# Expert layer regrouped into 48 expert tiles, routing moved into the attention loop, two thirds of the expert weights copied to bf16 in DRAM meanwhile

## The chip, the cores and the metric

The kernel runs on the eight NeuronCores of one Trainium2 chip, one sequence of 2048 tokens per core, every core with all the weights. The cores don't exchange data. The time is that of the slowest core, in microseconds on the device. A profile is one execution of the program recorded by the hardware profiler; all rows here are from core 2, the slowest one of that execution.

## The reference

One transformer layer on x, 8 sequences of 2048 tokens by 1024 features:

```
x = x + delta_net(layernorm(x)) @ Wout
x = x + moe(layernorm(x))

delta_net: 16 heads of 64; Q, K, V = h@Wq, h@Wk, h@Wv; beta = sigmoid(h@Wbeta + b); K normalised per head
           for each token:  err = v - W k;  W += beta * err k^T;  o = W q
moe:       logits = h @ Wg.T + bg                      16 experts
           two largest logits, softmax over the two -> weights cw
           gate, up = h @ Wgu[e] + bgu[e]               1024 -> 2 x 1024, even columns gate, odd columns up
           gate = min(gate, 7); up = clip(up, -7, 7)
           y_e  = ((up + 1) * gate * sigmoid(1.702 * gate)) @ Wd[e] + bd[e]
           out  = sum over the two experts of cw * y_e
```

All weights are inputs in fp32; the kernel multiplies in bf16. Only two of 16 experts are needed for a token: 4096 pairs of token and expert per core, 256 per expert on average.

## The kernel before, in words

Tokens lie in 16 tiles of 128. `x_sb` holds all of x in fp32 in SBUF, 4 KB per tile and partition. Each of the five engine programs (`sp_prog`, `pool_prog`, `pe_prog`, `dve_prog`, `act_prog`) is a fixed order of instructions; semaphores tie them together. There are five stages.

Attention is a software pipeline of iterations i = -1 .. 16, each with eleven steps s. In iteration i the engines project tile i+1 (q, k, v, beta: L559, L566, L574), build the triangular inverse of tile i by squaring (L453, L461, L475) and run the state recurrence and output projection of tile i-1 (`state_read`, `solve`, `state_write_and_out`, L609). `h_transpose` (L436) turns the normalised tile; POOL copies 64 of its columns (L349), which `beta_proj` waits for. All of PSUM's eight banks are in use; `state_read`, `solve` and the outputs share bank BX. The attention weights are loaded with a cast from fp32 to bf16 by POOL's queue, x by SP's.

Routing follows when the last residual has been added. It goes by pairs of tiles: normalise (L948), transpose, logits (L687), the two largest by comparisons and sums of 16 columns, weights by an exponential, and the place of each pair of token and expert by a matmul with a triangle of ones (L696, L699). Each expert owns 512 places. The normalised tile is written to `h2d` in DRAM by SP's queue (L301), token ids are scattered to `idl` by POOL (L383), a thin zero write of `idl` stands ahead (L287). Two buffers hold a normalised tile until it is written. POOL issues the first five expert loads as soon as attention has ended.

The expert loop runs over 16 experts of four blocks of 128 places each, always all four. Per expert, the weights come as three loads with a cast of 4 MB fp32 to 2 MB bf16: gate (`gbuf`, two buffers, L366), up (`ubuf`, one buffer, L374), down (`wdbuf`, two buffers, L369). POOL gathers the tokens' rows from `h2d` (L406) and TensorE transposes them into `hfe`. Gate and up: each 128x128 block of weights is stationary while all 512 tokens pass, 64 matmuls each, interleaved (L724, L726). Bias, clipping and the gate function run on DVE and ACT (L1040 to L1049, L1218, L1222). Down: tokens are stationary, 512 weight columns pass, and a matmul of one row adds the bias (L742, L747). Each block leaves PSUM through one of two `outst` buffers (L1058, L1228), written to `oed` in DRAM by SP (L324); the next use of a buffer waits for that write.

The combine takes the tiles in order: for each of two slots POOL gathers the rows of `oed` (L426) into one of two buffers and DVE multiplies by the weight and adds to x (L1065); SP writes four tiles at a time.

What orders the work around the change: POOL's queue carries all cast loads and all indirect transfers in the order of issue, SP's queue the plain ones; both use the same 16 DMA engines. `load_gd(e + 1)` waits for the matmuls that free its buffers.

## Time and profile before

| | us |
|---|---|
| median of 3 executions | 1898.74 (1897.21 to 1999.35) |
| the profiled execution | 1890.96 |
| its slowest core, first to last instruction | 1889.4 |
| the cores' spans | 1857.5 to 1889.4 |
| TensorE busy | 1331.6 (70%) |
| VectorE busy | 852.5 (45%) |
| ScalarE busy | 529.7 (28%) |
| POOL busy | 223.0 (12%) |
| read from HBM, written | 252.02 MB, 29.41 MB |

Busy time is the union of an engine's instructions; matmuls overlap, so the mean duration of one is longer than the distance from one to the next. The granted clock is the share of TensorE's full clock that it was given in a stretch. A DMA's time to landing runs from its issue to its last byte. In the chain of waits each piece is the work, or the wait, on which the next depended; a wait put down to "another core or an unknown queue" is a DMA whose issue the profile couldn't name.

### The profile page before, as it was taken

Reading aid. Unit: us, or ns where it says so; the run is one execution under the profiler, and the core shown is the slowest. Engines: PE = TensorE matmul, PEld = TensorE weight load, DVE = VectorE, ACT = ScalarE, POOL = GpSimd, SP = SyncE. Lnnn points to the kernel's source line nnn. Section 1 sums busy time; section 2 is a strip of 40 time slices with the busy share of each in tenths; the row PEclk is TensorE's granted clock in tenths of the full one; section 3 lists DMA queues with packets and bytes.
Section 4 is the critical chain, followed back from the end, with each engine's and each line's share of the span. In section 5 each row is a group of like instructions: output and inputs, shape, how many; then the busy total and the mean of one; then the engine's idle time right before and its main releaser. Section 6 shows DMA issues by size and latency. Waiting matters only on the chain.

```text
span 1889.4 us, 39908 instructions; the slowest of 8 cores (1857.5 to 1889.4 us)
## 1 busy us (share of the span) xinstructions
PE 1331.6 (70%) x16304; PEld 732.1 (39%) x16304; DVE 852.5 (45%) x1832; ACT 529.7 (28%) x1025; POOL 223.0 (12%) x262
## 2 busy tenths in 40 slices
PE   3788888888888601216778978889888889889300
PEld 1555656665565401213333433334333334334100
DVE  2456565655666313643334433344433344434333
ACT  1445545554554301211112221122221122222000
POOL 1010010001001000221011110111110111110132
PEclk8789999999999755557889988899988999989755
DMA  9700000000000195332867778887778787773254
GB/s 174 185 3 3 3 3 3 3 3 3 3 3 3 19 167 72 34 23 45 154 138 139 140 145 157 155 143 135 147 154 158 151 145 143 142 153 71 64 164 150
DMA packets 46192, 174.86 MB, mean 93 GB/s; under 512 B 18880, under 2 KB 18880, under 8 KB 39360
## 3 DMA queue, kind: packets, MB, share of 16 engines
q0 software_dynamic: 17056, 134.35, 39.6%
q1 hardware_dynamic: 28960, 37.95, 7.8%
q8 instruction: 136, 2.23, 0.5%
q14 instruction: 40, 0.33, 0.1%
HBM read 252.02 MB, written 29.41 MB: 149 GB/s over the span
## 4 chain that ended last, share of the span: by engine, by line
PE 54%; DMA 21%; DVE 12%; ACT 5%; another core or an unknown queue 4%; issue 3%; POOL 1%; DVEq 0%; POOLq 0%; SPq 0%
DMA oed<-outst 13%; PE pb L724 12%; PE pb L726 12%; PE pb L742 8%; PE pb L566 5%; DMA hblk<-oed,dst_i 4%; PE pb L574 3%; DMA wq_sb<-wq 2%; PE pb L609 2%; PE pb L453 2%; PE pb L436 2%; PE pb L475 1%; PE pb L461 1%; DVE x_sb L1065 1%
## 5 line engine op out<-in xcount | busy, mean ns | idle before, releaser
L724 PE MATMUL pb<-hfe,gbuf 128*128 128x512 bf16 x1024 | 389.6, 380 | 0.9 <-DVE hfe L1026 0.9
L726 PE MATMUL pb<-hfe,ubuf 128*128 128x512 bf16 x1024 | 389.5, 380 | 0.0
L742 PE MATMUL pb<-wdbuf,gated 128*128 128x512 bf16 x1024 | 259.5, 411 | 129.8 <-DVE outst L1058 120.2
L742 PEld LDWEIGHTS pb<-wdbuf,gated 128*128 128x128 bf16 x1024 | 102.5, 104 | 265.6 <-issue 176.0
L1058 DVE CAST outst<-pb 128x512 bf16<-128x512 f32 x64 | 44.3, 692 | 336.6 <-DMA oed<-outst 209.5
L1218 ACT ACTIVATE sg<-g 128x512 bf16<-128x512 bf16 x128 | 80.6, 629 | 343.1 <-DVE g L1040 334.1
L1228 ACT ACTIVATE outst<-pb 128x512 bf16<-128x512 f32 x64 | 38.2, 597 | 401.2 <-DMA oed<-outst 216.3
L724 PEld LDWEIGHTS pb<-hfe,gbuf 128*128 128x128 bf16 x1024 | 100.4, 98 | 127.2 <-issue 8.8
L726 PEld LDWEIGHTS pb<-hfe,ubuf 128*128 128x128 bf16 x1024 | 100.4, 98 | 119.5 <-issue 1.1
L808 DVE TENSOR_TENSOR tt<-pb,tt 128x512 bf16<-128x512 f32 x160 | 110.1, 688 | 62.8 <-PE pb L475 62.3
L1091 ACT ACTIVATE mm<-pb 128x512 bf16<-128x512 f32 x160 | 95.3, 596 | 148.6 <-PE pb L453 148.0
L1040 DVE TENSOR_SCALAR g<-pb,bgug 128x512 bf16<-128x512 f32 x128 | 96.2, 751 | 86.3 <-PE pb L724 85.1
L352 POOL TENSOR_TENSOR tt<-mt,idrep 128x512 bf16<-128x512 bf16 x32 | 36.9, 1154 | 527.7 <-DVE mt L862 527.7
L406 POOL DMA_INDIRECT hblk<-h2d,eix_i x64 | 66.8, 1043 | 238.4 <-DMA eix_i<-idl 200.9
L1043 DVE TENSOR_TENSOR g<-g,sg 128x512 bf16<-128x512 bf16 x128 | 54.6, 426 | 89.0 <-ACT sg L1218 86.9
L1049 DVE SCALAR_TENSOR_TENSOR gated<-u,g 128x512 bf16<-128x512 bf16 x128 | 88.7, 693 | 4.5 <-DVE u L1045 0.2
L436 PE MATMUL pb<-id_bf,h_stage 128*128 128x128 bf16 x64 | 8.1, 306 | 116.3 <-DVE h_stage L948 116.3
L566 PE MATMUL pb<-wk_sb,hft 128*128 128x512 bf16 x256 | 80.8, 474 | 8.5 <-DMA wk_sb<-wk 7.9
L1222 ACT ACTIVATE u<-pb,bguu 128x512 bf16<-128x512 f32 x128 | 85.7, 670 | 0.0
L566 PE MATMUL pb<-wv_sb,hft 128*128 128x512 bf16 x256 | 63.8, 394 | 26.0 <-DVE ktok L838 18.7
L453 PE MATMUL pb<-mm,mt 64*64 64x64 bf16 x2560 | 75.5, 197 | 5.7 <-ACT mm L1091 4.8
L1094 ACT ACTIVATE mt<-pb 128x512 bf16<-128x512 f32 x128 | 76.8, 600 | 0.2
(162 smaller groups left out, 1817.9 us busy)
## 6 DMA issues: line engine op xcount, KB each, us to landing
gbuf<-wgate POOLq DMA_DIRECT2D x16, 2048.0 KB, 27.6
wdbuf<-wd POOLq DMA_DIRECT2D x16, 2048.0 KB, 14.1
ubuf<-wup POOLq DMA_DIRECT2D x16, 2048.0 KB, 16.1
...
out<-x_sb SPq DMA_DIRECT2D x4, 2048.0 KB, 7.5
...
wk_sb<-wk POOLq DMA_DIRECT2D x1, 2048.0 KB, 18.1
wv_sb<-wv POOLq DMA_DIRECT2D x1, 2048.0 KB, 31.3
```

The source lines that it names most:

```text
L453: mm = pe.matmul(psum[BA][HALF[r], js], cur_t[HALF[r], js], cur[HALF[r], js], start=(j == 0), stop=(j == 7))
L566: mm = pe.matmul(psum[bank][:, :], hft[t % 2][:, dc, 64 * g:64 * g + 128], w[:, dc, g * 512:(g + 1) * 512], start=(dc == 0), stop=(dc == N ...
L724: mg = pe.matmul(psum[j % 2][:, :], gbuf_t[sl][:, dc, j * 128:(j + 1) * 128], hfe_t[sl][:, dc, :], start=(dc == 0), stop=(dc == NC8 - 1))
L726: mu = pe.matmul(psum[2 + j % 2][:, :], ubuf_t[:, dc, j * 128:(j + 1) * 128], hfe_t[sl][:, dc, :], start=(dc == 0), stop=(dc == NC8 - 1))
L742: pe.matmul(psum[4 + dh][:, :], gated[:, fc * CAP + s * 128:fc * CAP + s * 128 + 128], wdbuf_t[sl][:, fc, dh * 512:(dh + 1) * 512], start= ...
L808: ve.tensor_tensor(out=acc, in0=psum[BC][:, :], in1=acc, op=ALU.add)._wait_ge(s_Tm, lvl(t, k, sub) + 1).then_inc(s_Te, 1)
L1040: ve.tensor_scalar(out=g1_scr[pj], in0=psum[pj][:, :], scalar1=bgug_col[sl][:, j:j + 1], scalar2=7.0, op0=ALU.add, op1=ALU.min)._wait_ge(s ...
L1049: ve.scalar_tensor_tensor(out=gated[:, j * CAP:(j + 1) * CAP], in0=u1_scr[pj], scalar=1.0, in1=g1_scr[pj], op0=ALU.add, op1=ALU.mult)._wai ...
L1091: ac.activation(out=mm_[sub][k % 2], in_=psum[BA][:, :], func=AF.Copy)._wait_ge(s_sqa, lvl(t, k, sub) + 1).then_inc(s_ea, 1)
L1094: ac.activation(out=mt_[sub][k % 2], in_=psum[BB][:, :], func=AF.Copy)._wait_ge(s_sqb, lvl4(t, k, sub) + 1).then_inc(s_eb, 1)
L1218: ac.activation(out=s_scr[pj], in_=g1_scr[pj], func=AF.Sigmoid, scale=1.702)._wait_ge(s_g1, n + 1).then_inc(s_sg, 1)
L1222: ac.activation(out=u1_scr[pj], in_=psum[2 + pj][:, :], func=AF.Identity, bias=bguu_col[sl][:, j:j + 1])._wait_ge(s_up, n + 1).then_inc(s_ ...
```

## The change

Routing moves into the attention loop, which gets two more iterations (i to 18). In iteration i, tile i-2 is normalised by `bn_stats` (also used now for the first normalisation, instead of a sum on DVE and squares on ACT), transposed through bank BX, and its logits taken; tile i-3 gets its two largest (`max` of 8), weights, running counts per expert and places. The down bias, weighted per token, is a matmul into BX and is added to x there (`bias_down`, `add_bias`). Each expert has a region of 2048 places in `idl`, so no pair is dropped. Tiles 0 to 9 of x are spilled to DRAM (`xsp`) once done and read back at the end of the loop; their SBUF holds expert weights from then on.

From the first tile's projection on, POOL issues two DMAs per expert from DRAM to DRAM that cast up and down weights to bf16 (`precast`, 32 in all). Gate weights stay fp32.

After the last tile, DVE works out how many tiles of 128 each expert needs, and which expert each of 48 tiles belongs to; tiles beyond the needed ones belong to the last expert. The loop takes the 48 tiles in three streams (0..15, 47..32, 16..31) in turn, each stream with weight buffers of its own. A tile's weights are fetched by indirect DMAs whose row numbers are raised by 1,000,000 times `NPC` or 1 where the stream's previous tile has the same expert; they exceed the bound given, and such rows are skipped. Gate and up are computed with 128 tokens passing each weight block, the down projection as before but without its bias row. The combine gathers into 32 buffers. The input arrays are laid out to match (`wgu` in rows of 2048, gate and up biases in one array).

```diff
-CAP = 512
-SLT = 4
+NSP = 10
+NTL = 48
+REG = 2048
+NPC = 4
+BIG = 1.0e6
...
-    oed_d = nc.dram_tensor("oed", [E * CAP, D], BF16, kind="Internal").ap()
+    oed_d = nc.dram_tensor("oed", [NTL * 128, D], BF16, kind="Internal").ap()
+    xsp_d = nc.dram_tensor("xsp", [NSP * 128, D], F32, kind="Internal").ap()
+    wsu_d = nc.dram_tensor("wsu", [E * 128, NC8 * D], BF16, kind="Internal").ap()
+    wsd_d = nc.dram_tensor("wsd", [E * 128, NC8 * D], BF16, kind="Internal").ap()
...
+        def stream_of(n):
+
+            return n % 3, n // 3, (n // 3, NTL - 1 - n // 3, NTL // 3 + n // 3)[n % 3]
...
+            for t in range(NT + 1):
+                if t < NT:
+                    sp.wait_ge(s_rsv, 5 * t + 5)
+                    sp.dma_start(out=h2d_d[t * 128:(t + 1) * 128, :], in_=h2b[t % 2]).then_inc(d_h2[t % 2], 16)
+                if 1 <= t <= NSP:
+                    sp.wait_ge(s_bx, 2 * t)
+                    sp.dma_start(out=xsp_d[(t - 1) * 128:t * 128, :], in_=xs(t - 1)).then_inc(d_sp, 16)
...
+            for n in range(NTL):
+                tile = stream_of(n)[2]
+                sp.wait_ge(s_de[0], n + 1)
+                sp.wait_ge(s_de[1], n + 1)
+                sp.dma_start(out=oed_d[tile * 128:(tile + 1) * 128, :], in_=outst[n % 4]).then_inc(d_oe[n % 4], 16)
+                if n == NTL - 2:
+                    sp.wait_ge(s_dn, NTL - 2)
+                    for t in range(NSP):
+                        sp.dma_start(out=x_back[t], in_=xsp_d[t * 128:(t + 1) * 128, :]).then_inc(d_xb, 16)
...
+            def precast(e):
+                rows = slice(e * 128, (e + 1) * 128)
+                gp.dma_start(out=wsd_d[rows, :].rearrange("p (c w) -> p c w", w=D), in_=wd_d[e]
+                             ).then_inc(d_pc, 16)
+                gp.dma_start(out=wsu_d[rows, :].rearrange("p (c w) -> p c w", w=D), in_=wup2_d[e]
+                             ).then_inc(d_pc, 16)
...
+            done_e = 0
+            for i in range(-1, NT + 3):
+                f = i + 1
+                if f < NT:
+                    gp.tensor_copy(hft[f % 2][:, :, 128:192], hft[f % 2][:, :, 0:64]
+                                   )._wait_ge(s_hTe, f + 1).then_inc(s_hA, 1)
+                    while done_e < min(E, (4 * (f + 1)) // 3):
+                        precast(done_e)
+                        done_e += 1
+                    for sub in range(2):
+                        gp.tensor_tensor(out=tt_[f % 2][sub], in0=mt_[sub][0], in1=idrep, op=ALU.add
+                                         )._wait_ge(s_Mt, 4 * f + 2 * sub + 2).then_inc(s_T0, 1)
+                if i == 3:
+                    gp.wait_ge(d_pre, 16)
+                    gp.wait_ge(s_pay, 2)
+                if i >= 3:
+                    scatter_ids(i - 3)
+                if i == NT - 3:
+                    gp.wait_ge(d_sp, 16 * NSP)
+                    load_gu(1, E - 1)
+                if i == NT - 2:
+                    gp.wait_ge(s_q, 2 * NT)
+                    load_gu(0, 0)
+                    load_dn(0, 0)
+                if i == NT - 1:
+                    gp.wait_ge(s_gr, 4 * NT)
+                    load_dn(1, E - 1)
...
+            def gather_gu(n):
+                st_, _, tile = stream_of(n)
+                for q in range(NPC):
+                    gp.indirect_dma_start(
+                        out=gu_w[st_][:, 2048 * q:2048 * (q + 1)], out_offset=None, in_=wgu_d,
+                        in_offset=IndirectOffsetOnAxis(ap=wpi_i[:, tile * NPC + q:tile * NPC + q + 1], axis=0),
+                        bounds_check=last_piece, oob_is_err=False).then_inc(d_gu[st_], 16)
+                gp.indirect_dma_start(
+                    out=gu_w[st_][:, NC8 * D:16 * D], out_offset=None, in_=wsu_d,
+                    in_offset=IndirectOffsetOnAxis(ap=wdi_i[:, tile:tile + 1], axis=0),
+                    bounds_check=last_row, oob_is_err=False).then_inc(d_gu[st_], 16)
+                if n >= 3:
+                    gp.wait_ge(s_g1, 8 * (n - 3) + 8)
+                    gp.wait_ge(s_u1, 8 * (n - 3) + 8)
+                gp.indirect_dma_start(
+                    out=bias_f[st_], out_offset=None, in_=bgu_d,
+                    in_offset=IndirectOffsetOnAxis(ap=wdi_i[:, tile:tile + 1], axis=0),
+                    bounds_check=last_row, oob_is_err=False).then_inc(d_gu[st_], 16)
+            def gather_dn(n):
+                st_, _, tile = stream_of(n)
+                gp.indirect_dma_start(
+                    out=dn_w[st_], out_offset=None, in_=wsd_d,
+                    in_offset=IndirectOffsetOnAxis(ap=wdi_i[:, tile:tile + 1], axis=0),
+                    bounds_check=last_row, oob_is_err=False).then_inc(d_dn[st_], 16)
+            def gather_h(n):
+                tile = stream_of(n)[2]
+                gp.indirect_dma_start(
+                    out=hblk[n % 4], out_offset=None, in_=h2d_d,
+                    in_offset=IndirectOffsetOnAxis(ap=ids_i[:, tile:tile + 1], axis=0)).then_inc(d_h[n % 4], 16)
+            gp.wait_ge(s_ix, IX_RID)
+            gp.wait_ge(d_ids, 16 * 2 * NT)
+            gp.indirect_dma_start(
+                out=idg[0:NTL, :], out_offset=None, in_=idl_d.rearrange("(a b) c -> a (b c)", b=128),
+                in_offset=IndirectOffsetOnAxis(ap=rid_i[0:NTL, 0:1], axis=0)).then_inc(d_idg, 16)
+            for i in range(2):
+                gp.wait_ge(d_h2[i], 16 * NT // 2)
+            gp.wait_ge(s_ids, 1)
+            for n in range(3):
+                gather_h(n)
+            gp.wait_ge(d_pc, 16 * 2 * E)
+            gp.wait_ge(s_ix, IX_W)
+            gather_gu(2)
+            gather_dn(2)
+            gather_h(3)
+            for n in range(NTL):
+                if n + 3 < NTL:
+                    gp.wait_ge(s_up, 2 * n + 2)
+                    gather_gu(n + 3)
+                if 1 <= n < NTL - 2:
+                    gp.wait_ge(s_dn, n)
+                    gather_dn(n + 2)
+                if n + 4 < NTL:
+                    gp.wait_ge(s_xp, n + 1)
+                    gather_h(n + 4)
+            gp.wait_ge(s_slot, 1)
+            for i in range(4):
+                gp.wait_ge(d_oe[i], 16 * NTL // 4)
+            for j in range(NT):
+                t = (j + NSP) % NT
+                for slot in range(2):
+                    gp.indirect_dma_start(
+                        out=y_in[2 * j + slot], out_offset=None, in_=oed_d,
+                        in_offset=IndirectOffsetOnAxis(ap=slot_i[:, 2 * t + slot:2 * t + slot + 1], axis=0)
+                    ).then_inc(d_y[j], 16)
...
                 pe.wait_ge(s_oe, c)
+                if sub == 0 and t >= 1:
+                    pe.wait_ge(s_lc, t - 1)
+                    pe.wait_ge(s_bx, max(2 * (t - 2), 0))
...
+            def r_transpose(t):
+                pe.wait_ge(s_oe, min(2 * (t + 2), 2 * NT))
+                if t >= 2:
+                    pe.wait_ge(s_bx, 2 * t - 2)
+                transpose8(BX, h2b[t % 2], s_rsv, 5 * t + 5, s_h2T)
...
+            def bias_down(t, nh):
+                if nh == 0:
+                    if t == 0:
+                        pe.wait_ge(d_bd, 16)
+                    if t < NT - 1:
+                        pe.wait_ge(s_lc, t + 2)
+                    pe.wait_ge(s_tv, tv(t, 14))
+                    pe.wait_ge(s_cwe, t + 1)
+                else:
+                    pe.wait_ge(s_bx, 2 * t + 1)
+                pe.matmul(psum[BX][:, :], cwT[0:E, :], bd_sb[0:E, nh * 512:(nh + 1) * 512],
+                          start=True, stop=True).then_inc(s_bdm, 1)
...
+                    if 2 <= i <= NT + 1 and s == 7:
+                        r_transpose(i - 2)
+                    if 2 <= i <= NT + 2 and s == 8:
+                        r_logits_prefix(i)
+                    if 3 <= i <= NT + 2 and s in (9, 10):
+                        bias_down(i - 3, s - 9)
...
+            def gate_up(n, h):
+                st_, r, _ = stream_of(n)
+                if h == 0:
+                    pe.wait_ge(s_xe, n + 1)
+                    pe.wait_ge(d_gu[st_], 16 * 6 * (r + 1) if st_ == 2 else 16 * (2 + 6 * r))
+                if n >= 1:
+                    pe.wait_ge(s_g1, 8 * (n - 1) + 4 * h + 4)
+                    pe.wait_ge(s_u1, 8 * (n - 1) + 4 * h + 4)
+                for f in range(4):
+                    for dc in range(NC8):
+                        w0 = dc * D + (4 * h + f) * 128
+                        rhs = hxT[n % 2][:, dc * 128:(dc + 1) * 128]
+                        first, last = (f == 0 and dc == 0), (f == 3 and dc == NC8 - 1)
+                        mg = pe.matmul(psum[2 * h][:, f * 128:(f + 1) * 128], gu_w[st_][:, w0:w0 + 128], rhs,
+                                       start=first, stop=last)
+                        mu = pe.matmul(psum[2 * h + 1][:, f * 128:(f + 1) * 128],
+                                       gu_w[st_][:, NC8 * D + w0:NC8 * D + w0 + 128], rhs, start=first, stop=last)
+                mg.then_inc(s_g, 1)
+                mu.then_inc(s_up, 1)
+            def down(n):
+                st_, r, _ = stream_of(n)
+                pe.wait_ge(s_gated, 2 * n + 2)
+                pe.wait_ge(d_dn[st_], 16 * (r + 1))
+                pe.wait_ge(s_de[0], n)
+                pe.wait_ge(s_de[1], n)
+                for fc in range(NC8):
+                    for dh in range(2):
+                        mm = pe.matmul(psum[4 + dh][:, :], gated[n % 2][:, fc * 128:(fc + 1) * 128],
+                                       dn_w[st_][:, fc * D + dh * 512:fc * D + (dh + 1) * 512],
+                                       start=(fc == 0), stop=(fc == NC8 - 1))
+                mm.then_inc(s_dn, 1)
+            x_transpose(0)
+            for n in range(NTL):
+                gate_up(n, 0)
+                if n >= 1:
+                    down(n - 1)
+                if n + 1 < NTL:
+                    x_transpose(n + 1)
+                gate_up(n, 1)
+            down(NTL - 1)
...
+            def r_norm(t):
+                ve.tensor_scalar(out=ln2[:, 15:16], in0=ln2[:, 12:13], scalar1=ln2[:, 14:15], scalar2=None,
+                                 op0=ALU.mult)._wait_ge(s_rsa, 2 * t + 2).then_inc(s_rsv, 1)
+                if t >= 2:
+                    ve.wait_ge(d_h2[t % 2], 16 * (t // 2))
+                    ve.wait_ge(s_h2T, t - 1)
+                ve.tensor_scalar(out=h2b[t % 2], in0=xs(t), scalar1=ln2[:, 14:15], scalar2=ln2[:, 15:16],
+                                 op0=ALU.mult, op1=ALU.subtract
+                                 )._wait_ge(s_rsv, 5 * t + 4).then_inc(s_rsv, 1)
...
+            def add_bias(t, nh):
+                half = xs(t)[:, nh * 512:(nh + 1) * 512]
+                ve.tensor_tensor(out=half, in0=psum[BX][:, :], in1=half, op=ALU.add
+                                 )._wait_ge(s_bdm, 2 * t + nh + 1).then_inc(s_bx, 1)
...
+                    if 2 <= i <= NT + 1:
+                        if s == 0:
+                            r_stats(i - 2)
+                        elif s == 1:
+                            r_aggr(i - 2)
+                        elif s == 4:
+                            r_norm(i - 2)
+                        elif s == 8:
+                            r_logits(i - 2)
+                    if 3 <= i <= NT + 2:
+                        if s == 0:
+                            top_max(i - 3)
+                        elif s == 1:
+                            top_masks(i - 3)
+                        elif s == 2:
+                            top_second(i - 3)
+                        elif s == 3:
+                            top_weights(i - 3)
+                        elif s == 5:
+                            top_mix(i - 3)
+                        elif s == 6:
+                            top_expert(i - 3)
+                        elif s == 8:
+                            top_counts(i - 3)
+                        elif s == 9:
+                            top_place(i - 3)
+                            add_bias(i - 3, 0)
+                        elif s == 10:
+                            add_bias(i - 3, 1)
+
+
...
+            def gate_half(n, h):
+                st_ = stream_of(n)[0]
+                if n < 2:
+                    ve.wait_ge((d_ba, d_bc)[n], 16)
+                for f in range(4):
+                    ve.tensor_scalar(out=g1[h][:, f * 128:(f + 1) * 128], in0=psum[2 * h][:, f * 128:(f + 1) * 128],
+                                     scalar1=bias_f[st_][:, 4 * h + f:4 * h + f + 1], scalar2=7.0, op0=ALU.add,
+                                     op1=ALU.min)._wait_ge(s_g, 2 * n + h + 1).then_inc(s_g1, 1)
```

## Rows read from the trace of the kernel before

**Rows 1.** Span and mean granted clock, the slowest core.

```profile
core 2: 1889.4 us, clock 0.850
```

**Rows 2.** Busy by stage: stretch, its length, PE, PEld, DVE, ACT, POOL, clock, DMA share, GB/s.

```profile
0.00:652.50 652.50, 528.10 (x12048) 365.09 (x12048) 360.12 (x726) 309.37 (x624) 52.64 (x65) 0.92 0.13 28
652.50:840.30 187.80, 31.33 (x544) 27.33 (x544) 87.71 (x434) 27.77 (x81) 33.45 (x42) 0.51 0.59 79
840.30:870.50 30.20, 4.06 (x33) 3.14 (x34) 2.77 (x4) 0.00 (x0) 8.87 (x11) 0.50 0.42 59
870.50:1769.20 898.70, 768.14 (x3680) 336.50 (x3680) 360.72 (x636) 192.52 (x320) 91.05 (x114) 0.92 0.72 136
1769.20:1889.40 120.20, 0.00 (x0) 0.00 (x0) 41.20 (x32) 0.00 (x0) 36.96 (x32) 0.51 0.44 142
```

**Rows 3.** Pieces of the chain that ended last: start, us, what.

```profile
670.69 61.66 another core or an unknown queue
...
840.26 11.65 DMA idl<-tid_i,dst_i
...
870.49 0.58 PE pb L724
...
905.26 19.27 DMA oed<-outst
...
1707.07 9.58 DMA oed<-outst
```

**Rows 4.** One line of POOL, once per tile: duration ns min/median/max, first and last start.

```profile
L349 POOL COPY hft<-hft x16: 608/609/611, 12.6 to 577.6; 128x512 bf16<-128x512 bf16 x16
```

**Rows 5.** Busy in 37 us of attention, columns as in rows 2.

```profile
299.00:336.00 37.00, 31.93 (x759) 22.54 (x760) 23.77 (x49) 19.19 (x39) 2.92 (x3) 1.00 0.01 3
```

**Rows 6.** TensorE in order of time in attention: start, us, instructions merged.

```profile
302.20 1.96 PE L574 MATMUL pb<-hft,wq_sb 128*128 128x128 bf16 x32
...
319.53 0.62 PE L436 MATMUL pb<-id_bf,hst 128*128 128x128 bf16 x8
322.13 0.54 PE L559 MATMUL pb<-wbeta_sb,hft 128*128 128x8 bf16 x16 [1.98 <-POOL hft L349]
```

**Rows 7.** VectorE in order of time in the same iteration.

```profile
303.15 1.21 DVE L785 TENSOR_REDUCE colscr<-x_sb 128x1 f32<-128x1024 f32 x1
...
306.96 0.16 DVE L794 SCALAR_TENSOR_TENSOR colscr<-colscr 128x1 f32<-128x1 f32 x1
...
312.07 0.81 DVE L802 TENSOR_SCALAR hst<-x_sb,colscr 128x1024 bf16<-128x1024 f32 x1
...
319.15 0.69 DVE L808 TENSOR_TENSOR tt<-pb,tt 128x512 bf16<-128x512 f32 x1
```

**Rows 8.** DMA issues by tile: count, KB each, median us to landing.

```profile
wdbuf<-wd POOLq DMA_DIRECT2D x16, 2048.0 KB, 14.1
...
out<-x_sb SPq DMA_DIRECT2D x4, 2048.0 KB, 7.5
...
wout_sb<-wout POOLq DMA_DIRECT2D x1, 2048.0 KB, 59.2
...
hblk<-oed,dst_i POOLq DMA_INDIRECT x32, 4.0
```

**Rows 9.** Landings of the down weights; the longest is the last of five loads queued together.

```profile
DMA to landing us min/median/max: 13.4/14.1/76.1
```

**Rows 10.** POOL in order of time: start, us, idle before it in brackets.

```profile
949.28 0.98 POOL L406 DMA_INDIRECT hblk<-h2d,eix_i  x1 [0.30 <-issue]
```

**Rows 11.** All issues of the token gather: ns min/median/max, first and last start.

```profile
L406 POOL DMA_INDIRECT hblk<-h2d,eix_i x64: 942/984/1517, 854.9 to 1694.8; - x64
```

**Rows 12.** TensorE's down projection in order of time, beside a short and a long wait.

```profile
905.32 3.61 PE L742 MATMUL pb<-wdbuf,gated 128*128 128x512 bf16 x16 [0.23 <-ACT outst L1228]
...
925.56 5.22 PE L742 MATMUL pb<-wdbuf,gated 128*128 128x512 bf16 x16 [10.60 <-DVE outst L1058]
```

**Rows 13.** The combine's additions: busy us, mean ns, idle before them and its releaser.

```profile
L1065 DVE SCALAR_TENSOR_TENSOR x_sb<-hblk,cwsel,x_sb 128x1024 f32<-128x1024 bf16 x32 | 41.2, 1287 | 72.3 <-DMA hblk<-oed,dst_i 71.4
```

986 lines of the change are left out of this document (456 added, 530 removed).

## The prediction, made before the change was run

> **What bounds the kernel now.** I read the cores first, then busy time by stage, the chain of waits that ended last, and then single stretches. The slowest core spans 1889.4 us [rows 1]; its execution took 1890.96 us, 7.8 under the median of 1898.74, and the sum is made against this execution. Five stages follow each other [rows 2]: attention 652.5 us with TensorE busy 528; routing 187.8 with TensorE busy 31; 30.2 to bring ids and first tokens; the expert loop 898.7 with TensorE busy 768; the combine 120.2 with TensorE idle. In the chain, routing holds one gap of 61.66 us, and each expert but the last stands in a wait of 19.27 falling to 9.58 us until outputs reach memory, 15 in all [rows 3]. So TensorE bounds attention and most of the loop, latency the rest.
>
> **The change, part by part.**
>
> *Routing inside attention.* A tile's normalisation, logits, top-2 and counts run two and three iterations behind its attention. The 187.8 us stage goes and each iteration grows. One takes (577.6 - 12.6)/15 = 37.7 us now [rows 4]; in 37.0 us TensorE is busy 31.9, VectorE 23.8, ScalarE 19.2 [rows 5]. Added on TensorE: eight transposes 0.6, nine logit matmuls 0.5 (16 of the beta projection take 0.54), counts 0.2, two bias matmuls 0.5 [rows 6, 12]: 1.8 us. Added on VectorE, at the prices of the same shapes: four statistics passes at 0.7 for one reduction of 1.21, a normalisation 0.8, some 22 small operations at 0.16 to 0.2, two 512-wide additions 1.4 [rows 7]: about 7.3 us net. ScalarE gains a 1 us copy and loses a 1 us square. Most of this has room, but at an iteration's end VectorE has none: `add_bias` now stands there, the next `state_read` waits for its bank, and `h_transpose` is queued behind that. Late there by counts 0.6, placement 0.6, two additions 1.4 and the bias matmul between them 0.4: 3.0 us. Iteration: +1.8 + 3.0 = +4.8 (bounds: +1.8 with all of VectorE hidden, +9.1 with none). Fifteen iterations hold it: +72. Two further ones hold only routing of the last tiles, a chain of some 25 small operations and five of 0.7 to 1 us each time: +14 in all. POOL waits for each tile's placement before its two scatters, with the next `hft` copy queued behind; VectorE is through by then, so this costs nothing while the cover holds. Routing ends at 652.5 + 72 + 14 = 739 us.
>
> *32 copies of 4.2 MB fp32 to 2.1 MB bf16 inside DRAM.* They are issued 2.7 per iteration on POOL's queue, behind attention's weights, through at 64.5 us [rows 8]. No row has a transfer from DRAM to DRAM. A load of the same source takes 14.1 us [rows 8], and 15.2 when five are queued on every core at once (76.1/5 [rows 9]): the low bound is 14.1. If bytes written weigh as bytes read, it is 15.2 x 1.5 = 22.8: the high one. I take 20, nearer the high, since eight cores reading at once already lengthen the load. The copies end at 64.5 + 640 = 704; behind them in the same queue stand six preloads at 14.1, until 789, and behind those the last tile's ids. Each iteration's h write and spill on SP's queue share the engines with them. A 0.25 MB write beside two queued loads landed within 19.27 us [rows 3]; two such, 38 us, fit in 42.5, so attention isn't held. (If that cover is gone, VectorE stands at the h buffer: see the rivals.) The Trainium skill, HBM Reference, Specifications, gives about 358 GB/s per core when both of a pair stream; at that share a copy's 6.3 MB would take 17.6 us, the queue would be empty at 712 and the loop would start 32 us earlier, an estimate.
>
> *Into the loop.* From the ids' landing to the first expert matmul it is 870.5 - 851.9 = 18.6 us [rows 3], for four blocks; one block and one more small gather: 11. The loop starts at 789 + 11 = 800, not 870.5. Were the queue empty at 739, it would be 739 + 11.65 [rows 3] + 17 = 768.
>
> *The loop.* 48 tiles of 128 tokens instead of 16 times four. A step has 128 matmuls of 128 columns. The query projection has that form, with a new weight block each time: 32 in 1.90 to 1.96 us, 59 ns each [rows 6], so 7.6; the down projection 16 in 3.6 with nothing added [rows 12]; transposes 0.5; two handovers near 0.2: 12.0 us with overlap of the ends. 48 x 12.0 = 576. VectorE spends 360.7/64 = 5.6 us per tile now [rows 2], ScalarE 3.0, and splitting each 512-wide evacuation in four adds under 2 to either: hidden. POOL issues eight indirect DMAs a step, skipped or not, at 0.98 + 0.30 [rows 10]: 10.3 of 12.0, hidden narrowly. The output wait goes: four staging buffers give it 36 us.
>
> An expert is fetched when its stream's expert changes: gate in fp32 14.1, up and down in bf16 6.5 each (a 2 MB write took 7.5 with its latency [rows 8]), 27 us for 42 before. The reference's own routing of its inputs fills 39 to 42 tiles per core and gives 15 or 16 fetches; on core 2 at steps 2, 5, 9, 11, 17, 18, 26, 27, 33, 34, 35, 39, 43, 44, 45. Each is issued two steps (24 us) ahead of need. Alone, gate and up take 20.6 + 2: on time. A second in the next step is wanted after 36 us and done after 20.6 + 6.5 + 20.6 + 4 for tokens and latency = 52: 16 late. A third is wanted after 48 and done at 83: 35 late. Two pairs, two triples and 3 at step 2: 105 us. Behind a long wait 16 matmuls took 5.22 instead of 3.6 us [rows 12]; about eight such, 15 us. Loop: 576 + 105 + 15 = 696, not 898.7.
>
> *The combine.* Each of 32 additions (1.29 us) waited for a gather into one of two buffers, idle 71.4 [rows 13]. With 32 buffers POOL's issue sets the pace: 3 until outputs land, 32 x 1.28 = 41, the last gather 4, two additions 3, the last write 5: 56 us, not 120.2. The spilled x returns beside the last two steps.
>
> **Sum:** 800 + 696 + 56 = 1552 us of span, 1554 as execution; taken as a median, **1555**.
>
> **Rivals.**
>
> *POOL bounds the loop* (0.13). No row has a bounds check; the slowest of 64 indirect issues took 1.52 [rows 11]. At 1.5 + 0.3 a step is 14.4: 691 + 60 of bunching, total 1607. Against it: the median is 0.98.
>
> *The copies are slow* (0.13). At 25 us they end at 864, the loop starts at 960, total 1712. For it: reads on all cores already stretch by 8%, and up to a dozen copies are queued, at which POOL itself may stand, with the `hft` copy behind it.
>
> *VectorE stretches attention* (0.06). At +9.1 routing ends at 803, the loop starts at 831: 1583.
>
> *The skip doesn't skip* (0.05): the side of slower, and the change not doing what it says. A gather whose rows all exceed its bound may move data all the same. Then each of 46 steps fetches 27 us: 1242 + 96 for tokens, total some 2190. It decides from 1043 us of loop, 22 us a step. No row speaks for or against.
>
> *h writes starve behind the copies* (0.03). The 61.66 us gap is such a write behind five loads [rows 3]; two h buffers give 85 us of grace, less when a dozen copies are queued. Were each held like this and the spill too, an iteration would take 50: some 90 us more of attention, half of it before the queue drains anyway: 1600. The Trainium skill, DMA: Bandwidth & Descriptors, Queues, rings and completion order, says that an engine takes turns between queues packet by packet. The 19.27 us landing beside loads agrees with turns; the 61.66 us gap had a write of many small pieces ahead of it, and both are why I keep this small.
>
> **How the numbers follow.** Forecast 0.60, rivals as given. Low end: copies at 14.1 (start 768) and half the bunching, 768 + 634 + 56 = 1458, and a little less if iterations grow by 1.8 only. High end: the slow copies. Range **1440 to 1700**. About 2% (38 us) is what a measurement of this kernel can tell from no change; every case but one lies 180 us or more below the time before, so faster 0.93, same 0.02, slower 0.05.
>
> **What would show it.** Right: steps of 12 us with hardly a gap where nothing is fetched; waits of 15 to 35 us at paired fetches; copies landing 20 us apart; ids landing near 789 though the last tile was placed near 739; a combine paced by POOL. Wrong: DMA busy all through the loop (no skip), POOL without idle time in it, iterations over 50 us, or a first expert matmul before 770 or after 850.

## The result, and the profile after

The changed kernel takes **2151.07 us** (median of four, 2115.56 to 2156.01), beside 1897.97 us for the kernel before in the same session: a ratio of **1.1249, interval 1.1036 to 1.1461**. It is slower by an eighth, where 1555 us had been forecast. In every one of its executions cores 0 to 3 took longer than cores 4 to 7, so the two dies are read apart below.

The cores first, then busy time by stage of the slowest core (3) and of one on the other die (6), columns as in rows 2:

```profile
core 3: 2153.8 us, clock 0.775
...
core 6: 1920.4 us, clock 0.790
...
die 0 (median of its cores): 2118.8 us, clock 0.786
die 1 (median of its cores): 1937.9 us, clock 0.781
```

```profile
60.00:924.00 864.00, 476.42 (x8502) 321.96 (x8501) 300.86 (x715) 217.26 (x446) 66.36 (x82) 0.70 0.89 94
924.00:1052.00 128.00, 99.57 (x2224) 69.72 (x2218) 82.12 (x207) 55.89 (x117) 15.18 (x16) 0.89 0.22 22
1052.00:1206.00 154.00, 78.13 (x1534) 54.76 (x1534) 61.49 (x188) 38.78 (x79) 14.13 (x16) 0.67 0.73 88
...
1247.00:2088.00 841.00, 666.55 (x7292) 509.46 (x7290) 301.43 (x768) 192.80 (x529) 365.81 (x367) 0.89 0.53 139
2088.00:2154.00 66.00, 0.00 (x0) 0.00 (x0) 41.11 (x32) 0.00 (x0) 35.76 (x32) 0.53 0.84 289
```

```profile
60.00:903.00 843.00, 450.71 (x8420) 317.72 (x8485) 300.81 (x717) 216.36 (x445) 66.36 (x82) 0.71 0.90 96
...
1229.00:1855.00 626.00, 556.84 (x7240) 466.43 (x7288) 305.41 (x767) 195.92 (x528) 375.22 (x366) 0.94 0.80 207
1855.00:1920.00 65.00, 0.00 (x0) 0.00 (x0) 41.80 (x33) 0.60 (x1) 33.17 (x32) 0.54 0.85 295
```

Up to 924 us the copies run, and TensorE is busy 476 of 864 us at a granted clock of 0.70. Once they are through, the same work fills 99.57 of 128 us. Attention and routing end at 1206 instead of 739. Then comes what differs by die: the same 48 steps take 841 us on core 3 and 626 on core 6, for the same 7,290 matmuls. The combine's 66 us answer the 120.2 of [rows 2].

The copy of `hft`, once per tile, answers [rows 4], on cores 3 and 6:

```profile
L429 POOL COPY hft<-hft x16: 607/610/611, 14.7 to 1052.2; 128x512 bf16<-128x512 bf16 x16
```

```profile
L429 POOL COPY hft<-hft x16: 607/609/657, 14.7 to 1028.0; 128x512 bf16<-128x512 bf16 x16
```

An iteration takes (1052.2 - 14.7)/15 = 69.2 us where it took 37.7. The chain of waits on core 6, in the middle of one iteration (start, us, what), shows where it goes:

```profile
426.93 9.95 issue
436.87 0.63 PE pb L554 x16
...
445.12 15.95 issue
461.07 0.31 PE pb L624 x2
```

Between groups of matmuls with nothing but each other to wait for, TensorE stands 9.95 and 15.95 us with the word "issue": no semaphore that the profile sees. In the whole chain of the page, issue holds 26%, where it held 3% in before. The queues in 90 us around it:

```profile
q0 software_dynamic: 368, 7.87, 95.7%
...
q8 instruction: 5, 0.08, 0.9%
```

The copies' queue takes 95.7% of all engines. The queue of kind instruction moved five packets.

### The profile page after: what moved, and what is told of

The parts are those of the page before. It is cut to its first block, busy times and chain, and to the rows that moved or that the text cites. A ratio compares the mean times of both kernels' runs of the same rounds, so it can differ in the third digit from the quotient of the medians.

```text
span 2153.8 us, 46636 instructions; the slowest of 8 cores (1920.4 to 2153.8 us)
## 1 busy us (share of the span) xinstructions
PE 1343.2 (62%) x19698; PEld 968.8 (45%) x19698; DVE 811.6 (38%) x1979; ACT 512.3 (24%) x1185; POOL 512.1 (24%) x548
## 3 DMA queue, kind: packets, MB, share of 16 engines
q8 instruction: 163, 2.67, 0.6%
## 4 chain that ended last, share of the span: by engine, by line
PE 54%; issue 26%; DVE 7%; DMA 6%; ACT 3%; another core or an unknown queue 2%; POOL 2%; POOLq 0%; DVEq 0%; SPq 0%; ACTq 0%
PE pb L845 9%; PE pb L847 9%; PE pb L860 8%; PE pb L662 7%; PE pb L670 4%; PE pb L546 3%; PE pb L529 2%; DMA wq_sb<-wq 2%; PE pb L568 2%; PE pb L705 2%; PE pb L554 2%; DMA sc_dn<-wsd,wdi_i 1%; DMA idl<-pay,dst_i 1%; PE pb L624 1%
## 5 line engine op out<-in xcount | busy, mean ns | idle before, releaser
L1236 DVE TENSOR_SCALAR g<-pb,bias_f 128x128 bf16<-128x128 f32 x384 | 108.1, 345 | 487.7 <-remote 421.2
L1410 ACT ACTIVATE u<-pb,bias_f 128x128 bf16<-128x128 f32 x384 | 109.8, 368 | 679.2 <-remote 521.0
L568 PE MATMUL pb<-tt,mm 64*64 64x64 bf16 x2560 | 85.7, 210 | 109.7 <-issue 109.0
L847 PE MATMUL pb<-hxT,sa_gu 128*128 128x128 bf16 x1024 | 143.6, 241 | 9.7 <-issue 9.5
L845 PE MATMUL pb<-hxT,sa_gu 128*128 128x128 bf16 x1024 | 144.2, 241 | 7.7 <-issue 6.6
L845 PE MATMUL pb<-hxT,sc_gu 128*128 128x128 bf16 x1024 | 141.7, 239 | 7.8 <-issue 6.1
L847 PE MATMUL pb<-hxT,sb_gu 128*128 128x128 bf16 x1024 | 140.6, 238 | 7.6 <-issue 7.6
L847 PE MATMUL pb<-hxT,sc_gu 128*128 128x128 bf16 x1024 | 141.3, 239 | 4.0 <-issue 3.9
L845 PE MATMUL pb<-hxT,sb_gu 128*128 128x128 bf16 x1024 | 141.0, 239 | 3.8 <-issue 2.8
L568 PEld LDWEIGHTS pb<-tt,mm 64*64 64x64 bf16 x2560 | 69.5, 125 | 116.3 <-issue 116.0
L845 PEld LDWEIGHTS pb<-hxT,sa_gu 128*128 128x128 bf16 x1024 | 112.4, 110 | 15.3 <-issue 15.1
L845 PEld LDWEIGHTS pb<-hxT,sb_gu 128*128 128x128 bf16 x1024 | 111.3, 109 | 11.5 <-issue 11.1
L847 PEld LDWEIGHTS pb<-hxT,sa_gu 128*128 128x128 bf16 x1024 | 112.2, 110 | 9.1 <-issue 9.1
L845 PEld LDWEIGHTS pb<-hxT,sc_gu 128*128 128x128 bf16 x1024 | 111.6, 109 | 9.9 <-issue 9.6
L847 PEld LDWEIGHTS pb<-hxT,sc_gu 128*128 128x128 bf16 x1024 | 111.6, 109 | 7.0 <-issue 7.0
L847 PEld LDWEIGHTS pb<-hxT,sb_gu 128*128 128x128 bf16 x1024 | 111.1, 109 | 4.8 <-issue 4.7
```

Of the source, the lines that this page charges most:

```text
L568: mm = pe.matmul(psum[BC][HALF[r], js], power[HALF[r], js], acc[HALF[r], js], start=(j == 0), stop=(j == 7))
L845: mg = pe.matmul(psum[2 * h][:, f * 128:(f + 1) * 128], gu_w[st_][:, w0:w0 + 128], rhs, start=first, stop=last)
L847: mu = pe.matmul(psum[2 * h + 1][:, f * 128:(f + 1) * 128], gu_w[st_][:, NC8 * D + w0:NC8 * D + w0 + 128], rhs, start=first, stop=last)
L1236: ve.tensor_scalar(out=g1[h][:, f * 128:(f + 1) * 128], in0=psum[2 * h][:, f * 128:(f + 1) * 128], scalar1=bias_f[st_][:, 4 * h + f:4 * h ...
L1410: ac.activation(out=u1[h][:, f * 128:(f + 1) * 128], in_=psum[2 * h + 1][:, f * 128:(f + 1) * 128], func=AF.Identity, bias=bias_f[st_][:, ...
```

## The experiments

### Which part slows attention: copies or routing

```diff
 # one copy (of after); up, down and bias read expert 0's rows
-while done_e < min(E, (4 * (f + 1)) // 3):
+while done_e < min(1, (4 * (f + 1)) // 3):
 # before with the copies, beside its own hft copy
+while done_e < min(E, (4 * (t + 1)) // 3):
+    for dst, src in ((wsd_d, wd_d), (wsu_d, wup_d)):
+        gp.dma_start(out=dst[rows, :]..., in_=src[done_e]).then_inc(d_pc, 16)
```

> The kernel after, but only expert 0's two DRAM-to-DRAM copies are made; the up, down and bias gathers of the loop read expert 0's rows for every expert (the fetched bytes and the skipped rows stay as they are, the result is that of wrong weights). Theory: the other 30 copies slow attention, 42 us an iteration without them and 74 with them, so the 16th hft copy comes at about 650 instead of 1052 and the last x_lo/x_hi row is done near 700; the loop is not changed by it, 11 us a step on cores 4 to 7 and 17.5 on cores 0 to 3, and the program takes 2150 - 400 = 1750 us. Rival: the slow iterations come from the interleaved routing itself; then the 16th hft copy stays near 1050 and the time near 2150. Second rival: the slow steps on cores 0 to 3 come from reading what was copied into DRAM; then both dies take 11 us a step and the time is about 1500.

> The kernel before, with the same 32 DRAM-to-DRAM copies added to its attention at the same points of POOL's program (nobody reads the copies; the first expert loads wait for their end). Theory: the copies alone slow attention, whatever routing does. Then before's 37.7 us an iteration becomes about 70 while copies run, the 16th hft copy comes near 950 to 1000 instead of 577.6, attention ends near 1050 instead of 652, and the time is near 1898 + 400 = 2300. Rival: copies slow attention only together with the interleaved routing (its DMAs wait behind them); then the 16th hft copy stays near 600, the copies end near 660, and the time is within 1900 to 1930.

With one copy: 1815.35 us (1802.29 to 1823.37), where 1750 had been expected. Before with copies: 2210.11 us, against 1910.71 of before in that session, ratio 1.1543 (1.1354 to 1.1733). The `hft` copies of each, on core 1:

```profile
L429 POOL COPY hft<-hft x16: 607/609/610, 14.7 to 699.4; 128x512 bf16<-128x512 bf16 x16
```

```profile
L353 POOL COPY hft<-hft x16: 602/609/611, 12.3 to 892.1; 128x512 bf16<-128x512 bf16 x16
```

Without the copies an iteration of the changed kernel takes 45.6 us; with them the kernel before goes from 37.7 to (892.1 - 12.3)/15 = 58.7. The copies do it alone, 300 us in before (400 were expected) and 336 in after, and interleaved routing isn't needed for it. The die's difference stays in the first (1810.1 against 1628.6 us for the slowest core of each die), so the copies don't make it. This loop still reads expert 0's copied rows; that reading copied rows isn't the cause either is shown by the runs on the loop below.

### Does the size of a copy's packets matter?

```diff
-gp.dma_start(out=wsd_d[rows, :].rearrange(...), in_=wd_d[e]).then_inc(d_pc, 16)
+for c in range(NC8):
+    gp.dma_start(out=dst[rows, c * D:(c + 1) * D], in_=src[e][:, c, :]).then_inc(d_pc, 16)
```

> The kernel after, with each copy issued as 8 pieces of 128 rows by 1024 elements (256 DMAs in place of 32, the same bytes). Theory: what counts is how long one packet of a copy holds a DMA engine (4.7 to 6 us now) while TensorE's instruction fetch waits behind it. If pieces give packets of an eighth, the gaps inside TensorE's groups of matmuls shrink from up to 16 us to 2, an iteration takes 42 to 50 us, and the program about 2150 - 300 to 400 = 1750 to 1850. Rival: what counts is that 32 copies' bytes occupy the engines at all, whatever the packet; then an iteration stays near 74 us and the time near 2150. POOL pays 224 more issues either way, some 15 to 20 us an iteration, beside its other work.

2129.26 us (2107.57 and 2150.95), the 16th `hft` copy at 985 to 1001 us. The pieces' packets, as the profile counts them, took 0.36 us each instead of 5.4, sixteen of them carry what one carried before, and nothing was won: my theory that the length of one such packet counts fell. What does count is seen in the trace's records of TensorE and of the instruction queue. The table has the gaps of over 3 us between the starts of two TensorE instructions in attention, and how many of them end within 1.5 us after a packet of the instruction queue has landed.

```
kernel, core, stretch us        gaps  sum us  end at a landing  packets of instructions
before, 2, 60:570                  0       0                 0    86
before with copies, 0, 60:700     37     210                36    60
before with copies, 5, 60:700     31     195                27    62
after, 3, 60:900                  49     318                38    68
after, 6, 60:900                  45     306                35    70
small pieces, 0, 60:900           45     277                33    76
```

By chance one in seven would end there (60 packets x 1.5 us in 640). In before with copies the gaps add up to 210 us on core 0, whose 16th `hft` copy came 317 us later than in before (894.8 against 577.6), and to 195 us of 279 on core 5. In after they add up to 318 us on core 3, 353 later than with one copy (1052.2 against 699.4). So the long gaps are two thirds to nine tenths of what the copies cost. The rest is in shorter gaps and in the clock: TensorE was busy 56 ns per matmul beside the copies (476.42 us for 8502, clock 0.70) and 45 once they were through (99.57 us for 2224, clock 0.89). In before one such packet came every 5.9 us. It carries 16.4 KB (in after 2.67 MB in 163), one for some 240 of TensorE's 39,396 matmuls and weight loads. TensorE stands until its next instructions have come, behind the copies. The Trainium skill, Runtime: NRT & Kernel Launch, Instruction fetch mechanics, says that each block holds 256 instructions and that crossing from one to the next is mostly hidden. In before's attention the trace agrees, no gap above 3 us; beside a full queue it does not hold.

### The same in a program of its own

Nine stages, each a fixed stream of TensorE beside one kind of DMA work.

```diff
+for i in range(2048):   # stages 0, 1, 2, 4; stage 3: 512 of 512 columns
+    pe.matmul(psum[2 + b][:, ...], wt, mv[:, 0:64], ...)
+for i in range(100):    # stages 5 to 8
+    pe.wait_ge(s_b, g - 1)          # VectorE's copy two groups back
+    for q in range(4): mm = pe.matmul(psum[g % 2][:, :], wt, mv, ...)
+    mm.then_inc(s_a, 1)
```

> A program of its own, in place of the whole computation (the output is zeros): nine stages, one after the other, of a fixed TensorE stream beside one kind of DMA work. Stages 0, 1, 2, 4: 2048 matmuls of 64 columns without any wait, alone (0), beside five cast copies DRAM to DRAM of one expert tensor each (1), beside seven cast loads into SBUF (2), beside five uncast copies from SP's queue (4). Stage 3: 512 matmuls of 512 columns beside five cast copies. Stages 5 to 8: 100 groups of four 512-column matmuls, each group answered by one VectorE copy, alone (5), beside 80 indirect gathers whose rows are all out of bounds (6), beside 80 gathers of 64-byte rows (7), beside 32 gathers of 4096-element pieces' size as the gate's (8). Theory of instruction fetch: stage 0 takes about 120 us with no gap; in stage 1, and in 2 if any full queue does it, each of some 8 fetches costs 3 to 16 us, 30 to 100 us in all; stage 3 has two fetches and stays within 10 us of 110. Rival: if PE is slowed by the power or memory state, stage 3 is stretched in the same proportion as stage 1. Theory for the loop's second cause: POOL's indirect issues stretch stage 6 or 7 against 5 on the cores of one die alone; by skipped rows only stage 6, by the issue itself both 6 and 7; rival: neither differs between the dies, and it is the mix of real fetches that does it (stage 8).

Length of each stage, from the first to the last TensorE instruction, range over the cores of each die:

```
stage                                   die 0           die 1
0  64 columns, alone                    61.0 to 62.3    61.4 to 62.5
1  64, beside cast copies DRAM to DRAM  119.8 to 124.2  120.0 to 124.4
2  64, beside cast loads into SBUF      103.5 to 106.5  103.2 to 106.2
3  512 columns, beside cast copies      110.1           110.1
4  64, beside uncast copies from SP     148.7 to 149.6  147.9 to 150.8
5  groups with VectorE, alone           101.4           101.4
6  beside 80 gathers, all rows skipped  191.2 to 201.3  101.8
7  beside 80 gathers of 64-byte rows    192.2 to 200.9  101.4 to 102.5
8  beside 32 gathers of gate pieces     112.8 to 120.1  101.5 to 104.1
```

Stages 0, 1 and 3 of core 1, with PE's busy time and number first and the clock and DMA share behind:

```profile
31.00:94.00 63.00, 63.00 (x2077) 63.00 (x2074) 0.00 (x0) 0.03 (x1) 1.00 0.02 4
94.00:213.00 119.00, 73.00 (x2024) 72.05 (x2021) 0.00 (x0) 2.69 (x5) 0.84 0.79 90
320.00:431.00 111.00, 111.00 (x543) 50.81 (x542) 0.00 (x0) 2.47 (x5) 1.00 0.82 95
```

One kind of copy doubles a stream of short matmuls. The long ones beside it take 110.1 us on all eight cores; no stage has them alone, but their clock is 1.00 and no gap between two starts exceeds 1 us. Some four packets of instructions in 110 us (1024 matmuls and weight loads, 240 each) come in time, some seventeen in 61 don't. In stage 1 of core 1, TensorE had started 4531, 4787, 5043, 5299 and 5555 matmuls and weight loads of the program when five packets in a row landed: 256 more each time, so it had used up one packet when the next arrived. The stage's gaps of over 1 us add up to 41 to 48 us of the 59 lost, and of 55 such gaps on six cores 54 end within 1.5 us after a landing. That settles it against power or memory, which would have stretched stage 3. It needs neither a cast nor POOL's queue (stage 4), nor a destination in DRAM (stage 2). Stages 6 and 7 show the second cause of the lost time, at issues that move next to nothing: 12 to 14 gaps on each of cores 0, 1 and 3, 86 to 95 us in sum, and none of them ends at the landing of an instruction packet. It is another cause than the first.

### What makes the loop long on one die

```diff
 # no gathers of weights            # all skipped
-    gather_gu(n + 3)                -in0=et, in1=epv, op=ALU.is_equal
-    gather_dn(n + 2)                +in0=et, in1=et, op=ALU.is_equal
 # none skipped, 64-byte rows
-out=dn_w[st_], in_=wsd_d, ...
+out=tiny[st_][5], in_=bgu_d, ...
```

> As the run with one copy, but no weight or bias is gathered in the loop: each of the three streams keeps the weights that it was first loaded with (wrong weights for most tiles); only the one gather of h a step is left of POOL's eight indirect DMAs. Theory: the eight indirect DMAs a step, skipped rows included, are what makes TensorE's steps long on cores 0 to 3: then both dies take 10.5 to 11 us a step, the loop is about 520 us, and the time about 700 + 40 + 520 + 64 = 1330. Rival: the slow steps have another cause (instruction fetch, clock); then cores 0 to 3 still take 17 us a step and the time is near 1650.

> As the run with one copy, but every weight and bias gather of the loop has all its rows out of bounds: POOL issues the same eight indirect DMAs a step and no weight byte moves (wrong weights for most tiles). If the issue or the skipped rows make TensorE slow on one die, that die stays at 17 us a step and the program near 1750 to 1820 us; if it is the fetched bytes, both dies take 11 us a step and the time is that of the run without gathers, about 1540.

> As the run with one copy, but the seven weight and bias gathers of a step are gathers of 64-byte rows into scratch, none of them skipped (wrong weights for most tiles): the same number of issues, 128 real small rows each. Skipped rows as the cause: both dies at 11 us a step, about 1540 us; the indirect issue as the cause: one die still at 17 us, 1750 to 1820.

1541.78, 1859.23 and 1815.34 us. Spans and clocks by die, one fence for each in that order:

```profile
die 0 (median of its cores): 1514.9 us, clock 0.854
die 1 (median of its cores): 1525.3 us, clock 0.851
```

```profile
die 0 (median of its cores): 1795.5 us, clock 0.830
die 1 (median of its cores): 1503.8 us, clock 0.862
```

```profile
die 0 (median of its cores): 1793.1 us, clock 0.830
die 1 (median of its cores): 1515.9 us, clock 0.856
```

Seven gathers a step without a weight byte cost one die some 280 us (1795.5 and 1793.1 against 1514.9), and without them both dies are equal. So it is neither the bytes, nor the reading of copied rows, nor the skipped rows, but the issue. In after, TensorE's down projection and POOL in one step on core 3, in order of time:

```profile
1603.55 0.99 POOL L459 DMA_INDIRECT sc_gu<-wgu,wpi_i  x1 [0.27 <-issue]
...
1604.07 1.24 PE L860 MATMUL pb<-sc_dn,gated 128*128 128x512 bf16 x5 [0.37 <-issue]
1604.81 0.99 POOL L463 DMA_INDIRECT sc_gu<-wsu,wdi_i  x1 [0.27 <-issue]
...
1605.54 1.12 PE L860 MATMUL pb<-sc_dn,gated 128*128 128x512 bf16 x4 [0.23 <-issue]
1606.07 1.00 POOL L470 DMA_INDIRECT bias_f<-bgu,wdi_i  x1 [0.27 <-issue]
...
1611.53 0.61 DVE L1236 TENSOR_SCALAR g<-pb,bias_f 128x128 bf16<-128x128 f32 x2 [9.66 <-remote]
```

While POOL issues one indirect DMA after another, at a pitch of 1.26 us, TensorE gets out three to five matmuls and stands; VectorE, whose matmuls were done before the first of these lines, starts at 1611.53, after 9.66 us of waiting for a signal. Over the whole loop TensorE starts 13.7 instructions per us on core 3 while POOL issues indirect DMAs (466 us of it) and 21.8 otherwise; on core 6 it is 22.8 and 24.6. The longest waits of both over the loop on core 3, and on core 6 VectorE's and the one for fetched biases:

```profile
ACT u L1410 <- remote: 521.0, 44, 56.8
DVE g L1236 <- remote: 421.2, 44, 10.1
```

```profile
DVE g L1236 <- PE pb L845: 237.9, 93, 9.7
...
PE pb L845 <- DMA bias_f<-bgu,wdi_i: 56.1, 13, 7.3
```

### Which issues hold the others

```diff
+# beside 100 groups: indirect of 128 rows (1), plain by POOL (2), by SP (3),
+# POOL copies (4), indirect of 16 rows (5), indirect spaced by three copies (6)
+# 7: 2048 x 64 columns beside 80 indirect; 8, 9: 128, 64 columns beside copies
```

> A program of its own in place of the whole computation (the output is zeros). Stages 0 to 6: 100 groups of four 512-column matmuls, each answered by one VectorE copy, beside: nothing (0), 80 indirect gathers of 128 rows of 64 bytes (1), 80 plain DMAs of the same bytes issued by POOL (2) and by SP (3), 80 POOL copies (4), 80 indirect gathers of 16 rows (5), 32 indirect gathers with three POOL copies ahead of each (6). Stage 7: 2048 matmuls of 64 columns with no handshake beside 80 indirect gathers. Stage 8: 2048 matmuls of 128 columns, stage 9: 2048 of 64 columns, both beside five cast copies DRAM to DRAM, in 9 one at a time. Known from the first such program: alone 101.4 us, beside indirect gathers 191 to 201 on one die and 101.8 on the other; 64 columns alone 61, beside copies 120. Theory: only the indirect issue stands in the way, so 1 is near 195 on one die and 2, 3 and 4 are near 102 on both; 5 as 1 if it is the instruction, less if it is its rows; 6 near 102 to 140, as POOL pauses. 7 near 61 on both dies if only the signals between engines are held, longer if TensorE's own instructions are. 8: fetches come every 14 us instead of every 8 and each still costs, 113 us become 130 to 160; 9 near 100 to 120, as in the first program. Rival: any DMA that POOL issues holds the others, then 2 is near 195 too and the remedy is another queue.

Stages 1, 2 and 6 of core 5, on the held die of this run, each the first 102 us, and stage 7's first 62 us (PE, PEld, DVE, POOL):

```profile
107.00:209.00 102.00, 28.13 (x85) 7.67 (x82) 13.83 (x20) 79.49 (x80) 0.58 0.07 7
306.00:408.00 102.00, 94.38 (x401) 31.93 (x399) 69.17 (x100) 42.40 (x80) 1.00 0.07 7
...
814.00:916.00 102.00, 94.34 (x401) 31.99 (x400) 68.97 (x101) 91.63 (x89) 1.00 0.02 3
963.00:1025.00 62.00, 10.22 (x118) 6.89 (x116) 0.00 (x0) 48.48 (x49) 0.53 0.07 7
```

With indirect gathers and nothing else on POOL, TensorE gets through 85 matmuls in 102 us, a fifth of the 401 beside 80 plain DMAs issued by POOL. Gathers of 16 rows hold as long as those of 128 (whole stages 196 to 202 us and 190 to 199), so it is the instruction, not the rows. Three POOL copies between two issues remove it (101.8). Stage 7 has no handshake and still goes from 61 to 170 to 179 us on that die: TensorE's own instructions are held, not the signals alone. Cores 0 to 3 take 101.4 to 104.1 us in all of these, 61.1 to 62.8 in stage 7. Stage 8 took 128 to 137 us and stage 9 99 to 112: one copy at a time is no cure.

### Were the first loads in the way as well?

```diff
-load_gu(1, E - 1)   # and the other three, beside tiles 13 to 15
+# behind the loop over tiles
+load_gu(0, 0); load_dn(0, 0); load_gu(1, E - 1); load_dn(1, E - 1)
```

> As the run with one copy, but the first four weight loads of the expert loop (six tensors, 24 MB) are issued after the last scatter of ids instead of beside the last three iterations of attention. There the last hft copy came at 699 and routing ended at 849, 150 us where before took 75. Theory: the loads' full queue holds TensorE's instruction fetches in that stretch, as the copies do; then routing ends near 790, the loads (14 us a tensor) delay the first tiles, and the total moves by less than 40 us. Rival: the tail is long by its own chain (the last routing steps); then routing still ends near 850 and the total is 40 to 80 us longer.

1838.31 us, 23 above the run with one copy. On core 0 the last ids were scattered at 823 instead of 850, and the first tile came at 932 instead of 891. The loads in the queue held this stretch by some 27 us, less than half of what the theory said; most of its 150, 124, is the stretch's own.

### Versions that issue less

```diff
 # no copies: up and down gathered like the gate, in four pieces each
+for q in range(NPC): gp.indirect_dma_start(..., in_=wup_r, ...wpi_i...)
 # with a branch around the useless gathers (in both kernels)
+gp.reg_load(flag, wdi_i[0:1, tile:tile + 1])
+with gp.If_lt(flag, E * 128): real(n)
+with gp.Else():
+    for k in range(count // 16):
+        gp.dma_start(out=tiny[...], in_=bgu_d[0:1, 0:2]).then_inc(sem_, 16)
```

> The kernel after with no copies at all: up and down are gathered from the fp32 tensors in four pieces each, cast on the way, like the gate; 14 indirect DMAs a step in place of 8, the result is the full one. Attention as in the run with one copy, expert loop from about 900. By POOL's issue (14 x 1.27 us) a step takes 17.8 us, the loop 854, combine 65: about 1820 us on the die that is not slowed. If TensorE stands still while POOL issues, as the slow die's steps suggest, that die takes about 11 + 7 x 1.5 = 22 us a step and the program near 2030. Either way it is below the 2150 of after if the copies are its main cost.

> The kernel after with the same branch: the copies stay, and a stream that keeps its expert issues seven DMAs of 8 bytes instead of seven indirect gathers. Full result. The slow die's loop of 840 us should fall to 29 x 12 + 19 x 17.5 = 680 us, the time from 2150 to about 1990; nothing changes in attention (the 16th hft copy still near 1000 to 1050). If plain issues hold the others too, no change: 2120 to 2150.

> No copies in attention; up and down gathered and cast like the gate (13 gathers a fetched tile); and where a stream stays on its expert, POOL branches around the gathers and issues 13 DMAs of 8 bytes in their place, which only raise the semaphores. The result is the full one. If useless indirect issues were what the slow die paid for, of 48 steps 29 become short: 29 x 11 + 19 x (13 x 1.27 us and the loads behind them, 25 to 42) = 319 + 475 to 800 = 800 to 1120 us of loop, and about 900 + 800 to 950 + 65 = 1765 to 1915 us, below 2209 of the same kernel without the branch and about at or below before. If plain issues hold the others as well, it stays near 2100 to 2200.

Without copies and without the branch: 2208.82 us (2195.45 to 2236.71), slower than either case of the expectation. Its 14 indirect issues a step hold the slow die for (2129.7 - 906.2)/47 = 26.0 us a step. The fifth of the bare stream would give 11 + 0.8 x 14 x 1.27 = 25.2 there, and 11 + 0.8 x 8 x 1.27 = 19.1 for after, where 17.4 was measured: near, though TensorE's rate under the kernel's issues fell by less (13.7 against 21.8), so the price is an estimate. After with the branch: 1966.82 and 2025.08 us (1990 expected), the loop 657 us on core 0 (680 expected), the medians of the dies 12 and 46 us apart, attention as long as ever. Without copies and with the branch: **1770.61 us** (1762.38 to 1777.02), **ratio to before 0.9262, interval 0.9161 to 0.9362**. It beats both kernels. By die, and core 5 by stage:

```profile
die 0 (median of its cores): 1743.5 us, clock 0.821
die 1 (median of its cores): 1746.4 us, clock 0.818
```

```profile
60.00:681.00 621.00, 494.11 (x10721) 339.03 (x10721) 378.24 (x924) 269.84 (x562) 65.94 (x68) 0.86 0.12 27
...
870.00:1708.00 838.00, 623.86 (x7293) 497.79 (x7290) 305.35 (x768) 195.78 (x529) 462.84 (x642) 0.84 0.86 153
```

An iteration takes 43 to 45 us. The loop of 838 us now stands for its fetches (DMA share 0.86), on both dies alike.

## Why the prediction was wrong, step by step

The forecast's 1552 us and what core 3 did: 16th `hft` copy 652 forecast by 42.5 us an iteration, 1052 measured, +400. From there to the end of routing 87 and 154, +67. From there to the first tile 61 and 41, -20. The loop 696 and 841, +145. The combine 56 and 66, +10. Together +602: 2154 us of span.

- **"So attention isn't held": this step failed**, and with it the sign. The sum priced the copies as time in a queue, and looked only at what else *queues for data*: h writes and spill. TensorE's own instructions come by DMA too. Nothing in [rows 5, 6] shows that, since no gap was there; the instruction queue stands on the page in section 3, and attention's 700 and more short matmuls in an iteration need a new packet every 6 us. In its place: TensorE stood behind the copies for its next instructions, 306 to 318 us in after, and the copies cost 300 us in before and about 340 in after. The rival nearest to it, h writes that starve (0.03, 1600 us), named the right resource and the wrong victim.
- **A copy of 20 us: right.** The copies were through at 924 and 903 us, some 20.5 us each while they followed one another; the queue stood empty in between when POOL, late with attention, hadn't issued the next. Before with copies had them through at 743 to 785.
- **Routing adds 4.8 us an iteration: about right.** 43 to 45 us were measured with no copy and the branch, 45.6 with expert 0's, against 42.5. The tail was mis-sized: 87 us forecast from the last `hft` copy to the end, 124 with the loads out of the way, 150 with them. The tail took 75 in before [rows 2, 4], so the added rounds cost 49 and not 12: little of attention is left there to lie beside them.
- **"The loop starts at 800": missed** by the above; the hand-over itself took 41 us. The bound of the copies' queue never came into play.
- **Steps of 12 us, 696 in all: right in kind for one die, wrong for the other.** Core 6 needed 626 us, with steps of 11.1; what its steps took beyond that adds up to 77 us, 56 of them waits for gathered biases at fetches, where I had 105 and 15. Core 3 needed 841. The step that failed is "POOL issues eight indirect DMAs a step ...: hidden narrowly". POOL's time was hidden, as the 0.98 + 0.30 of [rows 10] say; what its issues do to TensorE wasn't. Before issues four in a row for each expert's 512 tokens, and its two dies took the same time. The rival "POOL bounds the loop" had the right instruction but took POOL's own time as the price.
- **The skip skips: right in bytes.** The loop with all gathers skipped moved 52.77 MB through POOL's queue and that with one copy 140.91: the 88 MB between them are 14 fetches of 6.3 MB. The page's sum of HBM reads can't be used for this, it counts skipped gathers in full (475.62 MB against 97.76 without gathers, 45 x 8.4 MB apart, at a DMA share of 0.17 over the loop). From the page of the all-skipped loop:

```profile
q0 software_dynamic: 50224, 52.77, 18.8%
...
HBM read 475.62 MB, written 34.75 MB: 279 GB/s over the span
```

  That the skip saves bytes and not issues is what made it worth so little.
- **Combine 56 us: near,** 64 to 66.
- The only case on the side of slower, a skip that moves data all the same, gave 2190 us for another reason than the one found. That its number lies near 2151 is chance; chance 0.05 for slower was far too small, since two loads that the kernel had never carried (32 long transfers beside attention, eight indirect issues a step) had no case of their own on that side.

The page DMA: Bandwidth & Descriptors, in the Trainium skill (Queues, rings and completion order), was drawn on for turns packet by packet. It has an engine drain a whole packet, typically 9 to 17 descriptors, before it turns to another queue. If what the profile counts as a packet is one, a packet of instructions waits 5.4 us for the copies' and 0.36 in small pieces; the stalls reached 15.95 us and didn't shrink. If sixteen of the small ones make one turn, it waits 16 x 0.36 = 5.8 us in either case, an estimate, and that stalls didn't shrink agrees; that they reached 15.95 us takes more than one turn. No run here tells which of the two holds.

**What stays open.** Why a packet of instructions waits as long as it does, and whether still smaller pieces would help. Why one die is held by indirect issues and the other isn't; all cores run the same program. Among the experiments it was cores 4 to 7 in the sessions on chips 9 and 12 and cores 0 to 3 in the one on chip 13, in every execution with runs of indirect issues in the loop or in the program of its own; with one session per chip, nothing here tells whether the chip sets it. (The copies cost an iteration much the same in both kernels, over all fifteen: 69.2 - 45.6 = 23.6 us in after and 58.7 - 37.7 = 21.0 in before.) That a skip by branch would bring more if POOL didn't have to raise semaphores with 13 small DMAs (0.52 us each, 390 of them) wasn't tried.
